# Source gathers of 127 rows on GpSimd, with the last row of each fetched by SyncE

## The diff under test

From group 6 on each source gather of GpSimd covers partitions 0 to 126. SyncE reads the four indices of partition 127 of the group into registers and copies the four rows by four transfers of 512 bytes, signalled on semaphores of their own, on which TensorE also waits. SyncE waits once for the index table ahead of its main loop.

```diff
+BY_ROW = 6
...
+        src_by_row = sems("src_by_row", AHEAD)
...
+        def gathered_by_row(g):
+            return 16 * QUAD * len(range(g, BY_ROW - 1, -AHEAD))
...
+            def gather_by_row(g):
+                q = g % AHEAD
+                if g >= AHEAD:
+
+                    sp.wait_ge(turned, turn_place[g - AHEAD + 1, "src"] + 1)
+                _, index = nc.values_load_multi_w_load_instructions(
+                    src_t[P - 1:P, QUAD * g:QUAD * (g + 1)], engines=[mybir.EngineType.SP],
+                    min_val=0, max_val=N - 1, skip_runtime_bounds_check_because="it is the number of a row of x")
+                for j in range(QUAD):
+                    sp.dma_start(src_x[P - 1:P, q, j, :], x[bass.ds(index[j], 1), :]).then_inc(src_by_row[q], 16)
...
+            sp.wait_ge(tables_made, 1)
             for t in range(STEPS + 2):
                 if has_nodes(t + 3):
                     load_x(t + 3)
                 if 2 <= t + 2 < GROUPS:
                     load_same(t + 2)
+                if BY_ROW <= t + 5 < GROUPS:
+                    gather_by_row(t + 5)
                 if has_nodes(t - 2):
                     store(t - 2)
...
                     pe.wait_ge(src_gathered[q], gathered(t - 1))
+                    if t - 1 >= BY_ROW:
+                        pe.wait_ge(src_by_row[q], gathered_by_row(t - 1))
...
-            def gather_rows(to, index, c, done):
+            def gather_rows(to, index, c, done, rows=P):
                 for j in range(QUAD):
-                    pool.indirect_dma_start(to[:, j, :], None, x[:, :],
-                                            bass.IndirectOffsetOnAxis(ap=index[:, c + j:c + j + 1], axis=0)).then_inc(done, 16)
+                    pool.indirect_dma_start(to[0:rows, j, :], None, x[:, :],
+                                            bass.IndirectOffsetOnAxis(ap=index[0:rows, c + j:c + j + 1], axis=0)).then_inc(done, 16)
...
-                gather_rows(src_x[:, q], src_first if g < FIRST else src_t, QUAD * g, src_gathered[q])
+                gather_rows(src_x[:, q], src_first if g < FIRST else src_t, QUAD * g, src_gathered[q],
+                            rows=P - 1 if g >= BY_ROW else P)
```

## The computation

```python
edge_input = concat([x[src], x[dst]], axis=-1)           # 25000 x 256
h = relu(edge_input @ msg_w1 + msg_b1)
message = h @ msg_w2 + msg_b2
messages = segment_sum(message, dst, num_segments=100000)
u = relu(concat([x, messages], axis=-1) @ upd_w1 + upd_b1)
out = layernorm(x + u @ upd_w2 + upd_b2)                 # 100000 x 128, float32
```

## The kernel as it stood

| | |
|---|---|
| median of 3 runs | 763.98 us (763.15 to 764.11) |
| profiled execution | 765.42 us, span 763.8 us |
| TensorE busy | 700.0 us, 92% |
| VectorE busy | 687.7 us, 90% |
| ScalarE busy | 654.8 us, 86% |
| GpSimd busy | 579.9 us, 76% |
| chain that ended last | PE 53%, POOL 16%, issue 7%, DMA 3% |

### One profiled run, no edit

How to read it: one execution, slowest core, us unless ns; L and a number is a source line. 1 busy time by engine, 2 the same in 40 slices (tenths; PEclk the granted TensorE clock), 3 DMA queues, 4 the chain that set the end, 5 groups by cost and what they waited for, 6 DMA issues and landing times.

```text
span 763.8 us, 14664 instructions
## 1 busy us (share of the span) xinstructions
PE 700.0 (92%) x4440; PEld 584.2 (76%) x4521; DVE 687.7 (90%) x1505; ACT 654.8 (86%) x1429; POOL 579.9 (76%) x599
## 2 busy tenths in 40 slices
PE   2999999999999999999999999999988998899740
PEld 2888888888888888888888888888867887788620
DVE  4799999999999999999999999999987898899740
ACT  1699999999999999999999999999987898898750
POOL 6777777777777777777777777777777777777776
PEclk9999999999999999999999999999999999999965
DMA  6856556656656656666565566566564555543341
GB/s 163 283 178 220 214 184 230 216 180 223 221 180 219 220 193 209 217 207 209 203 219 213 185 230 217 181 222 220 181 213 165 192 199 190 199 159 115 106 151 46
DMA packets 44800, 148.34 MB, mean 194 GB/s; under 512 B 14816, under 2 KB 22706, under 8 KB 32179
## 3 DMA queue, kind: packets, MB, share of 16 engines
q1 hardware_dynamic: 23793, 110.36, 40.6%
q0 software_dynamic: 18816, 37.01, 15.6%
q10 hardware_dynamic: 2112, 0.01, 0.2%
HBM read 84.80 MB, written 64.30 MB: 195 GB/s over the span
## 4 chain that ended last, share of the span: by engine, by line
PE 53%; POOL 16%; issue 7%; DMA 3%; DVE 1%; POOLq 1%; ACT 1%; ACTq 0%
PE out_ps L385 18%; PE turned_ps L345 10%; POOL dst_x L818 6%; POOL src_x L818 5%; POOL out L842 5%; PE pre_ps L353 4%; PE pre_ps L350 4%; PE pre_ps L351 3%; PE edge_ps L404 3%; DMA dst_x<-in_x,dst_t 3%; PE out_ps L372 3%; PE edge_ps L350 3%; PE edge_ps L353 3%; PE edge_ps L351 3%; DMA out<-node_z 1%
## 5 line engine op out<-in xcount | busy, mean ns | idle before, releaser
L515 ACT ACTIVATE node_z<-node_z,shift,scale 128x128 f32<-128x128 f32 x735 | 303.1, 488 | 0.0
L842 POOL DMA_INDIRECT out<-edge_z,out_t x196 | 195.0, 995 | 59.7 <-issue 58.2
L818 POOL DMA_INDIRECT src_x<-in_x,src_t x188 | 184.2, 980 | 57.3 <-issue 53.0
L818 POOL DMA_INDIRECT dst_x<-in_x,dst_t x188 | 184.1, 979 | 57.3 <-issue 55.1
L385 PEld LDWEIGHTS out_ps<-w_out,node_u 128*128 128x128 f32 x1568 | 208.4, 193 | 7.0 <-ACT node_u L497 0.7
L385 PE MATMUL out_ps<-w_out,node_u 128*128 128x128 f32 x1568 | 208.3, 276 | 4.3 <-DVE dst_xT L601 0.2
L622 DVE BATCH_NORM_STATS2 stats<-node_z 128x6 f32<-128x256 f32 x392 | 149.4, 423 | 1.8
L601 DVE TENSOR_TENSOR node_xT<-turned_ps,node_xT 128x512 fp32r<-128x512 f32 x196 | 134.4, 685 | 12.4 <-ACT node_xT L489 6.0
L617 DVE TENSOR_TENSOR node_z<-out_ps,node_x 128x512 f32<-128x512 f32 x196 | 133.0, 679 | 8.1 <-PE out_ps L385 8.0
L497 ACT ACTIVATE node_u<-pre_ps,b_u 128x512 f32<-128x512 f32 x196 | 133.8, 683 | 5.2 <-PE pre_ps L353 4.3
L489 ACT ACTIVATE node_xT<-turned_ps 128x512 fp32r<-128x512 f32 x196 | 115.0, 587 | 6.8 <-PE turned_ps L345 6.8
(11 more groups left out here) (95 smaller groups left out, 971.2 us busy)
## 6 DMA issues: line engine op xcount, KB each, us to landing
node_x<-in_x SPq DMA_DIRECT2D x49, 1024.0 KB, 5.1
out<-node_z SPq DMA_DIRECT2D x48, 1024.0 KB, 4.1
same<-goes_on SPq DMA_DIRECT2D x49, 128.0 KB
out<-edge_z,out_t POOLq DMA_INDIRECT x196
src_x<-in_x,src_t POOLq DMA_INDIRECT x188
dst_x<-in_x,dst_t POOLq DMA_INDIRECT x188, 3.7
out<-node_z SPq DMA_DIRECT2D x1, 832.0 KB
src_x<-in_x,src_first POOLq DMA_INDIRECT x8
```

Of the source, the lines that this page charges most:

```text
L515: scaled = act.activation(z, z, ACT.Identity, bias=shift[:, t % 2, b:b + 1], scale=scale[:, t % 2, b:b + 1])
L818: pool.indirect_dma_start(to[:, j, :], None, x[:, :], bass.IndirectOffsetOnAxis(ap=index[:, c + j:c + j + 1], axis=0)).then_inc(done, 16)
L842: pool.indirect_dma_start(out[:, :], bass.IndirectOffsetOnAxis(ap=index[:, j:j + 1], axis=0), rows[:, j, :], None, bounds_check=N - 1, oob ...
```

## Expected

TensorE was taken to bound the kernel first, GpSimd after it; 25 us back in the last two windows and some 8 us behind the last step gave 764 - 33 = 731, stated as 735 us, range 724 to 800.

## On the chip

New time over old: 1.354, so slower.

The kernel after takes 1033.63 us as a median of 4 runs (1032.15 to 1034.27), the kernel before 763.57 us. The ratio is 1.354, with an interval of 1.351 to 1.357. The forecast was 735 us.

The account below looks back on a forecast made before the run.

Parts of the forecast that it names:

- What bounds the kernel: Whole kernel: TensorE first, GpSimd after; 15.3 us of transfers a group against 14.1 us, lead used up near 550 us.
- 127 rows are laid out in another way: Source gathers: 127 is prime, so an even split leaves one share, where 128 rows make two packets for each of 16 engines.
- one share is one ring to fill, so the instruction is shorter: 172 source gathers on GpSimd: a saving of 0.2 us each, 34 us in all, already frees TensorE.
- The serial filling of one ring: Rival at the source gathers: 0.3 us more each, 172 x 0.3 = 52 us, 816 us; slower had 0.35.
- a gain of 33 us: End of the kernel: 25 us back in the last two windows, some 8 us more behind the last step.
- Later landing of the source rows: Source gathers: larger load on one engine lands rows some 3 us later, hidden by the destination gathers behind them.
- SyncE has room: SyncE's queue: has room for four row copies and an index load a group.

## Review

### Why the prediction was wrong

The forecast was 735 us, by a shorter gather; the change took the kernel from 763.6 to 1033.6 us.

**What bounds the kernel.** The reading was that TensorE bounds the kernel first and GpSimd after it: with 15.3 us of indirect transfers a group against 14.1 us of TensorE, GpSimd's lead runs out near 550 us. That GpSimd is the slower of the two held, and it counts from the start: before the change its 579.9 us of work and 174.3 us ahead of its transfers already fill 754.2 of 763.8 us, nearly without a pause. So what a source gather gets longer goes into the time one for one, and TensorE, busy for 99% from 150 to 550 us, hid none of it. The 188 source gathers grew from 184.2 to 454.7 us, by 270.5 us, and the span by 268.9 us.

**That 127 rows are laid out in another way.** This held too. 127 is prime, and the gather behaves as one share of 127 rows where 128 rows are 16 equal shares of 8 (a gather has as many equal shares as its rows allow, 16 at most). With 120 rows (15 shares of 8) in place of 127, from group 8 on instead of 6 and the rest of the change kept, the kernel took 768.15 us. The Trainium skill, "DMA: Bandwidth & Descriptors", section "Why a DMA increments its semaphore by 16 and not by 1", gives the rule that the number of engines is the largest one up to 16 that divides the outer sizes of both sides of the transfer. In a kernel whose source gathers had thirteen sizes in turn, the times agree (124 rows as 31, 122 rows as 61), though no run here shows which engine carried the rows.

**The step that failed: one share is one ring to fill, so the instruction is shorter.** It is longer, 2.55 us against 0.97 us. That is the main cause of the whole outcome: 172 gathers x 1.58 us = 272 us, and the kernel grew by 270 us. With 127 rows from group 8 on and without the row copies by SyncE it still took 1018.72 us. What the runs showed in place of a shorter instruction is a time of about 0.84 us plus 13.6 ns for each row of the share, within 0.05 us whatever the number of shares: 0.85 us for 16 rows in 16 shares, 0.96 us for 128, 1.3 us for a share of 31, 1.67 us for 61, 2.37 us for 113. The other rings (the lists of the other DMA engines) aren't left alone either. A gather of 128 rows makes 32 packets (18,816 over 588 transfers before). After the change 416 transfers still have 128 rows, so one of 127 makes (60,096 - 416 x 32) / 172 = 272, 17 for each of 16 engines. In the kernel with 124 rows from group 8 on, one makes 32 + (26,688 - 18,816) / 164 = 80, 5 for each. One packet for every eight rows of the share, rounded up, and one more, on all 16 engines, gives these counts, and for the kernel with thirteen sizes exactly the 28,416 that it shows. The bytes fit fillers of 4 bytes on the engines without rows: after the change the software queue moved 1.23 MB more although 0.09 MB of rows were gone, 1.32 MB over 172 x 15 x 127 places. So by counts and bytes GpSimd writes a list as long as the share for every engine, and only as many lists as there are shares hold rows. The content of the lists wasn't looked at.

The same page of the Trainium skill, section "Anatomy of one DMA — SWDGE (gpsimd) path", calls the generation of descriptors (the entries of such lists) small and variable, with many emitted before the cost shows. If the time of the instruction is that generation, which its growth with the share suggests and no run shows directly, the measurement differs and decides: 1.58 us more for a share of 127 rows than for one of 8.

**The size of the other side.** The serial filling of one ring was named as the strongest way to a slower kernel, at 0.3 us a gather and 816 us. The direction and roughly the mechanism of that rival were right, but the 0.3 us had no row behind it and was too small by a factor of five (1.58 us). The range ended at 800 us, below even that rival's own time. The trace of before had one form of indirect transfer, of 128 rows, so neither the sign nor the size of the term could be read from it, and a gain of 33 us was built on it. What a shorter gather would have given back is untested: no run here made them all shorter.

**Later landing of the source rows, and SyncE's part.** The landing was expected some 3 us later and hidden; after the change a source gather lands 8.1 us after its issue, and a destination gather 5.5 us where it took 3.7 us (for source gathers the trace of before has no such time). This isn't what counts, as GpSimd hardly pauses at all. That SyncE has room was right: the kernel of 1018.72 us, without row copies by SyncE, has a span 15.7 us below that of the full change, and eight gathers fewer of 127 rows (12.4 us) and shorter destination gathers (2.1 us) account for all but about 1 us. The kernel with 120 rows, SyncE's copies kept, is 4.7 us over the kernel before in all. A kernel with SyncE's copies beside gathers of 128 rows wasn't tried.

### What to carry to other kernels

Give an indirect gather of GpSimd a number of rows that 16 divides, or at least one whose largest divisor up to 16 leaves short shares; 128 rows cost 0.96 us and 127 cost 2.56 us, so padding up is cheaper than cutting off. This was measured for gathers of 512-byte rows; scatters of other sizes weren't tried. An instruction whose cost at a new size shows in no trace deserves a measurement before a gain is built on it, above all on an engine that has no pause: one kernel that cycles through the sizes gave the whole table in a single run.

### What the hardware showed that was not expected

A transfer of fewer rows can take longer on GpSimd and write more packets: 31 rows took 1.27 us, 128 rows 0.96 us, and a gather of 127 rows made 272 packets where one of 128 makes 32. Equal shares of 8 rows aren't quite alike either: 120 rows took 1.00 us against 0.96 us for 128, for which no run gives a reason. TensorE's mean granted clock was 0.88 (1.00 is 2.4 GHz) in the stretch from 250 to 350 us, where the waits for gathered rows had brought its busy share from 99% to 73%; before, it was 1.00 there. The mean mixes the two levels of 1.2 and 2.4 GHz. Closer up, TensorE was busy for 1.7 of the 5 us from 190 to 195 us at a clock of 1.00; the next 5 us had 0.59 and the 5 after them 0.72, though TensorE was busy for all of these last, and from 205 us it was 1.00 again.
